# Attention A: y of three fp32r products of split probabilities and values, in place of one fp32 product

## The edit

The values v, once in SBUF, are also rounded into v_high (fp32r, by ACT) and their remainder v - v_high is written to v_low (by POOL). Every turned block of probabilities is rounded into prob_t_high by ACT, and DVE subtracts it from the turned block in PSUM into prob_t_low; only that subtraction empties the bank. y is then the sum of three fp32r products (high by high, high by low, low by high) for each key block. A wait on the low parts of v stands before the y of row blocks 0 and 4. One semaphore that nobody waited on is dropped, and two that count the rounding of the latents and weights are merged with others.

```diff
@@ -500,7 +498,10 @@
         total = sb("row_total", [P, T])
         share = sb("row_share", [P, T])
         prob = sb("prob", [P, 2, S])
-        prob_t = sb("prob_t", [P, 2, T, P])
+        v_high = sb("v_high", [P, T, D], F32R)
+        v_low = sb("v_low", [P, T, D], F32R)
+        prob_t_high = sb("prob_t_high", [P, 2, T, P], F32R)
+        prob_t_low = sb("prob_t_low", [P, 2, T, P], F32R)
         y = sb("y", [P, 2, D])
         yt = sb("yt", [P, 2, KD, P])
 
...
@@ -562,13 +567,22 @@
             def ahead(i):
                 f.pool_rstd(pool, i)
                 f.pool_bias(pool, i)
+            def values_low(i):
+                for n in range(2):
+                    rows = slice(4 * n, 4 * n + 4)
+                    pool.wait_ge(rounded, ROUNDED * i + 2 * HALVES + n + 1)
+                    pool.tensor_tensor(v_low[:, rows, :], v[:, rows, :], high(v_high[:, rows, :]), ALU.subtract)\
+                        .then_inc(v_low_ready, 1)
             ahead(0)
+            values_low(0)
             ahead(1)
             with pool.Fori(1, B - 1) as i:
                 f.pool_rstd2(pool, i - 1)
+                values_low(i)
                 ahead(i + 1)
-            for i in (B - 2, B - 1):
-                f.pool_rstd2(pool, i)
+            f.pool_rstd2(pool, B - 2)
+            values_low(B - 1)
+            f.pool_rstd2(pool, B - 1)
 
 
         @block.scalar
...
@@ -593,12 +607,16 @@
 
             def prob_turned(i, q):
                 for n, js in enumerate(blocks(q)):
-                    if n % 2 == 0:
-                        key = ("p", q, n)
-                        act.wait_ge(ring_t.full(key), ring_t.uses(key, i) + 1)
-                        act.activation(prob_t[:, q % 2, js[0]:js[-1] + 1, :],
-                                       ring_t.view(key)[:, 0:len(js) * P].rearrange("p (j t) -> p j t", t=P),
-                                       ACT.Copy).then_inc(ring_t.emptied(key), 1)
+                    key = ("p", q, n)
+                    act.wait_ge(ring_t.full(key), ring_t.uses(key, i) + 1)
+                    act.activation(prob_t_high[:, q % 2, js[0]:js[-1] + 1, :],
+                                   ring_t.view(key)[:, 0:len(js) * P].rearrange("p (j t) -> p j t", t=P),
+                                   ACT.Copy).then_inc(prob_high_ready, 1)
+
+            def values_high(i, n):
+                key, rows = ("v", n), slice(4 * n, 4 * n + 4)
+                act.wait_ge(ring_s.emptied(key), ring_s.uses(key, i) + 1)
+                act.activation(v_high[:, rows, :], v[:, rows, :], ACT.Copy).then_inc(rounded, 1)
 
             def y_turned(i, q):
                 key = ("y", q)
...
@@ -622,6 +640,8 @@
                 latents(i, 1)
                 if before:
                     step(i - 1, T + 2)
+                for n in range(2):
+                    values_high(i, n)
                 for s in range(T):
                     if s > 0:
                         prob_turned(i, s - 1)
...
@@ -704,16 +724,15 @@
 
             def values(i, q):
                 pe.wait_ge(y_emptied, T * i + q)
-                if q == 0:
-                    for n in range(2):
-                        key = ("v", n)
-                        pe.wait_ge(ring_s.emptied(key), ring_s.uses(key, i) + 1)
+                if q == 0 or q == T // 2:
+                    pe.wait_ge(v_low_ready, 2 * i + 2 * q // T + 1)
                 for n, js in enumerate(blocks(q)):
                     key = ("p", q, n)
                     pe.wait_ge(ring_t.emptied(key), ring_t.uses(key, i) + 1)
-                    for j in js:
-                        ins = pe.matmul(y_bank[:, 0:D], prob_t[:, q % 2, j, :], v[:, j, :],
-                                        start=(j == 0), stop=(j == q))
+                    ins = three_products(pe, y_bank[:, 0:D],
+                                         lambda j: prob_t_high[:, q % 2, j, :], lambda j: prob_t_low[:, q % 2, j, :],
+                                         lambda j: v_high[:, j, :], lambda j: v_low[:, j, :], js,
+                                         first=js[0] == 0, last=js[-1] == q)
                 ins.then_inc(y_full, 1)
 
             def turn_y(i, q):
...
@@ -830,12 +849,12 @@
 
             def prob_turned(i, q):
                 for n, js in enumerate(blocks(q)):
-                    if n % 2 == 1:
-                        key = ("p", q, n)
-                        dve.wait_ge(ring_t.full(key), ring_t.uses(key, i) + 1)
-                        dve.tensor_copy(prob_t[:, q % 2, js[0]:js[-1] + 1, :],
-                                        ring_t.view(key)[:, 0:len(js) * P].rearrange("p (j t) -> p j t", t=P))\
-                            .then_inc(ring_t.emptied(key), 1)
+                    key, rows = ("p", q, n), slice(js[0], js[-1] + 1)
+                    dve.wait_ge(prob_high_ready, len(turned_blocks) * i + turned_blocks.index((q, n)) + 1)
+                    dve.tensor_tensor(prob_t_low[:, q % 2, rows, :],
+                                      ring_t.view(key)[:, 0:len(js) * P].rearrange("p (j t) -> p j t", t=P),
+                                      high(prob_t_high[:, q % 2, rows, :]), ALU.subtract)\
+                        .then_inc(ring_t.emptied(key), 1)
 
             def y_rows(i, q):
                 key = ("s", q)
```

More of the change, by code:

```diff
@@ L164, in __init__ @@
         self.share_done = sem("share_done")
-        self.scores_done = sem("scores_done")
     def memory(self, psum_bank):
@@ L475, in dve_scores @@
                           self.expd[:, :, :],
-                          self.share[:, :].unsqueeze(2).to_broadcast([P, T, E]), ALU.mult)\
-            .then_inc(self.scores_done, 1)
+                          self.share[:, :].unsqueeze(2).to_broadcast([P, T, E]), ALU.mult)
 R = 64
@@ L521, in blocks @@
             return [range(j, min(j + 4, q + 1)) for j in range(0, q + 1, 4)]
+        turned_blocks = [(q, n) for q in range(T) for n in range(len(blocks(q)))]
         def routed(s):
@@ L537, in attention_a @@
         y_full, y_emptied = sem("y_full"), sem("y_emptied")
-        w_loaded, w_high_ready, w_ready = sem("w_loaded"), sem("w_high_ready"), sem("w_ready")
-        lat_high_ready = sem("lat_high_ready")
+        w_loaded, w_ready = sem("w_loaded"), sem("w_ready")
+        rounded, v_low_ready, prob_high_ready = sem("rounded"), sem("v_low_ready"), sem("prob_high_ready")
+        ROUNDED = 2 * HALVES + 2
         shift_done, share_done = sem("row_shift_done"), sem("row_share_done")
@@ L579, in latents @@
                 act.activation(lat_both[0:R, cols], ring_s.view(key)[0:R, 0:BANK], ACT.Copy)\
-                    .then_inc(lat_high_ready, 1)
+                    .then_inc(rounded, 1)
                 act.activation(lat_high[:, cols], ring_s.view(key)[:, 0:BANK], ACT.Copy, scale=R ** -0.5)\
-                    .then_inc(lat_high_ready, 1)
+                    .then_inc(rounded, 1)
             def exps(i, q):
@@ L643, in _ @@
             act.wait_ge(w_loaded, 96)
-            act.activation(w_high[:, :, :], raw[:, :, :], ACT.Copy).then_inc(w_high_ready, 1)
+            act.activation(w_high[:, :, :], raw[:, :, :], ACT.Copy).then_inc(w_ready, 1)
             for h in range(HALVES):
@@ L785, in _ @@
                 f.pe_turn(pe, ring_s, 0, h)
-            pe.wait_ge(w_ready, 1)
+            pe.wait_ge(w_ready, 2)
             batch(0, False, True)
@@ L798, in _ @@
             f.dve_mean(dve, 0)
-            dve.wait_ge(w_high_ready, 1)
+            dve.wait_ge(w_ready, 1)
             dve.tensor_tensor(w_low[:, :, :], raw[:, :, :], high(w_high[:, :, :]), ALU.subtract)\
@@ L809, in latents @@
                 dve.wait_ge(ring_s.full(key), ring_s.uses(key, i) + 1)
-                dve.wait_ge(lat_high_ready, 2 * (HALVES * i + h + 1))
+                dve.wait_ge(rounded, ROUNDED * i + 2 * (h + 1))
                 dve.scalar_tensor_tensor(lat_both[R:P, cols], high(lat_high[R:P, cols]), -(R ** 0.5), ps[R:P],
```

## The computation

```python
x = x + _L0_attn_a_ref(_layernorm(x), ...)
...
latent = hidden_states @ W_basis.T
v = hidden_states @ W_v.T + b_v
...
scores = jnp.einsum('bqr,bkr->bqk', latent, latent) * (1.0 / math.sqrt(R))
scores = jnp.where(causal[None, :, :], scores, -jnp.inf)
att = jax.nn.softmax(scores, axis=-1)
y = jnp.einsum('bqk,bhkd->bhqd', att, v)
...
out = y @ W_o.T + b_o
```

## Where the time went without the edit

| | |
|---|---|
| median of 3 runs | 3367.17 us (3362.16 to 3367.79) |
| the profiled execution's own time | 3367.72 us |
| its span | 3365.4 us |
| PE busy, PE weight loads, DVE, ACT, POOL | 93%, 74%, 63%, 41%, 33% of the span |
| stretch 90 to 140 us (inside attention A), of 50 us | PE 47.05, DVE 34.30, ACT 19.48, POOL 9.33 us |
| stretch 340 to 390 us, of 50 us | PE 46.91, DVE 34.80, ACT 20.32, POOL 9.32 us |

### One profiled run, no edit

How to read it: one execution, slowest core, us unless ns; L and a number is a source line. 1 busy time by engine, 2 the same in 40 slices (tenths; PEclk the granted TensorE clock), 3 DMA queues, 4 the chain that set the end, 5 groups by cost and what they waited for, 6 DMA issues and landing times. The chain is left out here.

```text
span 3365.4 us, 52939 instructions
## 1 busy us (share of the span) xinstructions
PE 3114.8 (93%) x17906; PEld 2492.0 (74%) x17906; DVE 2117.4 (63%) x3699; ACT 1373.0 (41%) x2532; POOL 1124.8 (33%) x1050
## 2 busy tenths in 40 slices
PE   7999989999999995798898988989979999999997
PEld 6778768888888885555556655566558888888886
DVE  5766657745555553778777787777747745555553
ACT  2433423333344332446454364543623333344332
POOL 2111110016777674221302213022110015777775
PEclk9999989999999998999999999999989999999999
DMA  2220132234544543224233242332332233444453
GB/s 73 66 68 32 51 113 94 93 101 88 118 95 96 115 100 75 76 66 129 74 107 112 67 126 75 106 114 67 115 111 94 93 110 85 100 102 108 96 117 46
DMA packets 246935, 309.00 MB, mean 92 GB/s; under 512 B 21056, under 2 KB 204864, under 8 KB 246848
## 3 DMA queue, kind: packets, MB, share of 16 engines
q1 hardware_dynamic: 197696, 240.72, 22.5%
q0 software_dynamic: 49152, 67.14, 11.8%
HBM read 173.57 MB, written 117.44 MB: 86 GB/s over the span
## 5 line engine op out<-in xcount | busy, mean ns | idle before, releaser
L1136 ACT ACTIVATE f_act_out<-f_bank_g 128x512 f32<-128x512 f32 x384 | 229.3, 597 | 911.2 <-PE f_bank_g L94 911.2
L1284 DVE TENSOR_TENSOR f_h<-f_bank_u,f_act_out 128x512 f32<-128x512 f32 x384 | 265.3, 691 | 383.9 <-ACT f_act_out L1136 174.9
L94 PE MATMUL f_bank_o<-f_w_high,f_h_high 128*128 128x256 f32 x1536 | 432.3, 281 | 5.8 <-DVE f_h_low L1289 5.8
L94 PE MATMUL f_bank_o<-f_w_low,f_h_high 128*128 128x256 f32 x1536 | 431.4, 281 | 0.0
L94 PE MATMUL f_bank_o<-f_w_high,f_h_low 128*128 128x256 f32 x1536 | 431.3, 281 | 0.0
L94 PE MATMUL f_bank_g<-f_xt_high,f_w_high 128*128 128x512 f32 x768 | 312.2, 406 | 14.0 <-DVE f_w_low L998 9.8
L2021 DVE TENSOR_REDUCE b_row_shift<-b_bank_s 128x1 f32<-128x1024 f32 x256 | 310.5, 1213 | 21.6 <-PE b_bank_s L1840 20.5
L1730 ACT ACTIVATE b_prob<-b_bank_s,b_row_shift 128x1024 f32<-128x1024 f32 x256 | 284.6, 1112 | 75.5 <-DVE b_row_shift L2021 75.3
L94 PE MATMUL f_bank_g<-f_xt_high,f_w_low 128*128 128x512 f32 x768 | 301.0, 392 | 0.0
L94 PE MATMUL f_bank_u<-f_xt_high,f_w_low 128*128 128x512 f32 x768 | 300.7, 391 | 0.0
L94 PE MATMUL f_bank_u<-f_xt_high,f_w_high 128*128 128x512 f32 x768 | 300.5, 391 | 0.0
(11 more groups left out here) (230 smaller groups left out, 6692.8 us busy)
## 6 DMA issues: line engine op xcount, KB each, us to landing
prob_blocks<-b_blocks_t SPq DMA_DIRECT2D x64, 512.0 KB, 2.7
b_prob_t<-prob_blocks SPq DMA_DIRECT2D x192, 128.0 KB, 2.9
f_tok<-xn SPq DMA_DIRECT2D x32, 512.0 KB, 4.5
f_res<-x SPq DMA_DIRECT2D x32, 512.0 KB, 3.9
f_raw<-in_L_ffn_Wg SPq DMA_DIRECT2D x32, 512.0 KB, 4.3
f_raw<-in_L_ffn_Wu SPq DMA_DIRECT2D x32, 512.0 KB, 5.5
f_raw<-in_L_ffn_Wd SPq DMA_DIRECT2D x32, 512.0 KB, 7.5
a_x<-in_x SPq DMA_DIRECT2D x8, 1024.0 KB, 5.6
```

What stands on the lines that cost most here:

```text
L94: ins = pe.matmul(out, a(k), b(k), start=(first and n == 0), stop=(last and n == total - 1))
L1136: act.activation(act_out[:, f % 2, :], g_bank[f % 2][:, :], ACT.Gelu).then_inc(gelu_done[f % 2], 1)
L1284: dve.tensor_tensor(h[:, f % 2, :], u_bank[f % 2][:, :], act_out[:, f % 2, :], ALU.mult)\
```

## A guess before measuring

In attention A the PE was taken to set the pace for most of a batch, not its head. Per batch 2.9 - 0.2 - 0.6 - 0.7 - 0.4 = 1.0 us saved, 8 us in all: 3359 us, 3345 to 3378.

## Timing with the edit

New time over old: 1.0087, so slower.

| | before | after |
|---|---|---|
| median, us | 3366.64 (4 runs, 3362.16 to 3367.79) | 3395.09 (4 runs, 3394.41 to 3396.08) |
| the profiled execution's own time, span | 3367.72, 3365.4 | 3396.08, 3394.3 |
| PE, DVE, ACT, POOL busy, us | 3114.8, 2117.4, 1373.0, 1124.8 | 3113.7, 2179.2, 1401.8, 1165.2 |
| from one batch's store of x to the next, mean of the first six intervals, us | 52.0 | 56.2 |

The ratio after to before is 1.0087, 95% interval 1.0070 to 1.0105: slower by 28.5 us. All of it lies in attention A: the issue of the last batch's store of x moved from 437.79 to 466.20 us, 28.4 us later. Intervals between stores come from the issue times of those stores in the timeline of the DMA queue (80.92 and 392.88 us before, 80.91 and 418.40 us after, six batches between them).

A forecast was written before the change was run, and what follows sets the result against it.

The forecast's parts named there:

- POOL's subtractions: Head of a batch: two subtractions for v's low part, 2.8 us each, should just be done in time; no term charged.
- its way to a slower kernel: v's low part late every batch, DVE's extra work delaying more maxima: 2.5 us per batch lost, near 3379 us; slower 0.20.
- DVE's subtractions for the probabilities: Per batch: 0.7 us at the head, ahead of row maxima; 0.6 us at the end, holding the turn of y.
- The PE's saving: Products for y: three fp32r replace one fp32, 0.08 us saved on each of 36, 2.9 us a batch, 0.2 hidden.
- ACT's rounding of v ahead of the first exponential: Head of a batch: rounding v's second half, 1.02 us, stands before the first exponential; charged 0.4 us a batch.

## Looking back

### Why the prediction was wrong

It foresaw 3359 us, 8 us faster, in a range from 3345 to 3378; measured were 3395.09 us, 28.5 us slower.

**The step that failed: POOL's subtractions were judged only by when their result is there, and what they do to DVE meanwhile was put at nothing.** The prediction said that the two subtractions for the low part of v "should just be done in time", and its way to a slower kernel was that they come late. They were in time: nothing waited for them. But while POOL ran them, in one piece of 4.71 us, DVE came to four tensor_scalar of the layer norm that the change does not touch, and those took 5.33 us in place of 1.39. Behind them in DVE's order stands the next row maximum, and behind that the exponential, the turn and the PE. That is 3.94 us in each of seven batches, 27.6 us, and it is the main cause: with POOL's subtractions left out of all batches but the first, the kernel took 3368.55 us (ratio to before 1.0003); with only the split of the values v into high and low parts added to the kernel before, 3397.77 us (1.0086); and with the complete change, but one half of POOL's work ahead of the norm's factor and the other behind the layer norm, 3369.96 us (1.0010). The trace before had all that was needed to ask the question: DVE had no gap from 291.2 to 302 us, POOL's new work of several us had to fall into that stretch, as the second half of v is there only at 292.45 us, and the four tensor_scalar were among what DVE did there. What it did not show was an overlap of these two kinds of instruction, so the size could not be read from it.

The Trainium skill has the rule in "SBUF — State Buffer", section "Who interferes with whom": a DVE tensor_scalar that runs in a 2-port mode and a GpSimd instruction exclude each other, and whichever comes second is blocked for the whole of the first, while a reduction, or a DVE instruction with at most one SBUF input outside the 2-port modes, does not contend with GpSimd. The traces agree on who is held: the longest tensor_scalar took 2.44 us behind a POOL instruction of 2.38 us, in place of 0.40; tensor_tensor with one input from PSUM, statistics and reductions kept their lengths beside the same POOL instruction. Which mode the tensor_scalar ran in no trace shows; four of them took 1.38 us, about as long as four statistics of the same 256 elements (1.40 us).

**DVE's subtractions for the probabilities: right in kind, too small.** The forecast charged them with 0.7 us at the head of a batch and 0.6 us at its end, 10 us in all. Without them (and without POOL's) the kernel took 3352.11 us, ratio 0.9958 in place of 1.0003: they cost 15 us, 1.9 us a batch. The turn of y, which had never waited for its bank, waited 9.7 us in 12 places between 85 and 390 us, two in each batch. One is where the forecast had it, behind the turn of the probabilities of row block 7, but it is 1.0 us long and not 0.6. The other, 0.55 us at the turn of y of row block 3, was not foreseen.

**The PE's saving: the price was rounded up, and less of it arrived in batches where the clock fell.** A key block of y takes 0.36 us in three fp32r products, 0.43 us in one fp32 product, as foreseen. But the first trace's 3.45 us for eight fp32 products make 0.431 us each, so the difference is 0.071 us and not 0.08, which is 2.6 us for 36 key blocks in place of 2.9 (and eight times 2.9 would be 23 us, not 22). The forecast let 2.7 us a batch arrive. With neither subtraction in the way a batch took 50.0 us in place of 52.0, and the kernel 0.42% or 14 us less than before, 1.8 us a batch. What is missing goes with the granted clock: four batches of that kernel had a mean clock of 0.97 or 1.00 and took 49.2 to 49.7 us, about 2.4 us less than before; the other two had 0.93, with the PE busy 2 us longer, and took 51.1 us. That the clock is the cause there is read from these rows; no run changed it alone.

**ACT's rounding of v ahead of the first exponential: charged with 0.4 us a batch, and the traces bear that out.** The times can't tell: without the rounding the ratio was 1.0005, with it 1.0003, each known to 0.1%, which is 0.4 us a batch. In the profiled executions, one of each, a batch took 52.2 us without it and 52.6 with it. With it the PE waited 0.94 us in place of 0.19 for the first exponential, and then 0.16 to 0.52 us in place of 0.77 for the second.

Without the stall these terms nearly cancel: some 14 us gained by the PE (ACT's rounding already taken off), 15 us lost to DVE's subtractions. The two figures come from the same kernel without either subtraction, in which DVE also copies no turned block. That is why the change with POOL's work moved out of the way ends at 1.0010, slower by 0.1%, and not at the 0.24% faster that was forecast.

### What to carry to other kernels

Work for an engine with spare time is not free because nobody waits for its result: list what DVE executes during the stretch in which POOL will run, and if tensor_scalar with input and output in SBUF are among it and stand ahead of something that the PE needs, put POOL's instruction before or behind them. Each long POOL instruction there cost about its whole length; with one ahead of the norm's factor and the other behind the layer norm, no cost of them could be measured (3369.96 us, against 3368.55 with them left out). And where a mean duration of an untouched line more than doubles between two traces, begin with that line.

### What the runs showed that was not expected

- DVE's tensor_scalar of 128x256 f32 took up to 2.44 us in place of 0.40 us when it met POOL's tensor_tensor of 128x1024 (2.38 us), and POOL's instruction was not longer for it.
- The clock's fall cost little in one kernel and much in another. With POOL's work moved, the PE was busy 1.98 of 4.5 us, then had 4 us at a granted clock of 0.61, and batches with a mean clock of 0.93, 0.97 and 1.00 all took 52.3 to 52.7 us. In the kernel before it fell in some batches too: 2.64 of 4 us busy from 187.9 us, then 4 us at 0.66, in a batch of 52.2 us beside others of 51.7 to 52.1. In the kernel without DVE's and POOL's subtractions a mean clock of 0.93 went with 51.1 us, 0.97 and 1.00 with 49.2 to 49.7.
